# First attention of a hybrid block: exponentials taken from the score bank and transposed, bias rows issued first, a table of PSUM banks and new engine orders

### What is the reference?

```
x = conv_attention(x)      # layernorm, q; strided 7x7 depthwise conv of q gives 64 sample
                           # positions; keys and values from the sampled image;
                           # attn = softmax(q k^T), 8 heads, 256 queries x 64 keys;
                           # z = attn v @ mo_w + mo_b + x; out = gelu(ln(z) @ mlp_w + b) + z
t = t + landmark_attention(ln(t))   # 8 heads, 16 segments of 16 keys, 4 best segments a query
t = t + experts(ln(t))     # queries (8 heads) -> layernorm -> scores against 2 x 64 keys,
                           # top 16 of each, top 16 of their sums, softmax weights,
                           # gelu(t . down[e]) * w, summed over up[e]
```

### What was edited?

The second score product goes. ACT takes the exponentials straight out of the score banks, head by head with the negated maximum as a bias column, into a new buffer `e0`; PE transposes them into P0_0 and P0_1, and ACT copies these out. The splits, the transposes of the maxima, `E0` and its 256 KB of weights go. DVE hands over the maxima of each tile by itself. A bias row is one product of 256 columns, issued at the head of its stage, before the wait for the main operand. Each PE result gets its bank from a written table of digits, over all eight banks. The product buffer `prod` has its sixteen entries outside and the groups inside. All four orders are new; of these the diff shows the parts that the text speaks of.

```diff
 ORDERS = {
-    "tensor": """A1a.0 A1b.0 A2d.0 A3a.0 A3b.0 A3c.0 A4.0 F5a.0 A1a.1 F5b.0 F5c.0 NS.0 F6a.0 A1b.1 F6b.0 F6c.0 F7a.0
-        F7b.0 A2d.1 F8a.0 F8b.0 F9b.0 F9a.0 A3a.1 A3b.1 F9c.0 A3c.1 F8c.0 A4.1 F9d.0 F10a.0 F10b.0 F11a.0 F5a.1
-        F11t.0 A1a.2 F11b.0 F5b.1 F11c.0 F5c.1 F12.0 N0a.0 F6a.1 N0h.0 F6b.1 N0b.0 F6c.1 N0c.0 N0d.0 A1b.2 F7a.1
...
-        F11c.3 N3a.2 F12.3 N0a.3 N0h.3 N0b.3 N0c.3 N0d.3 N4.2 N5a.2 N0e.3 N5b.2 N0f.3 N0g.3 N4.3 N6a.2 N6b.2
-        N3a.3 N5a.3 N5b.3 N6a.3 N6b.3""".split(),
+    "tensor": """A1a.0 A1b.0 A2d.0 A3a.0 A3b.0 A3c.0 A4.0 F5a.0 A1a.1 F5c.0 A1b.1 NS.0 F6a.0 F6b.0 F6c.0 F7a.0 F7b.0
+        F8a.0 F8b.0 A2d.1 F9b.0 F9a.0 F8c.0 A3a.1 A3b.1 F9c.0 A3c.1 A4.1 F9d.0 F10a.0 F10b.0 F5a.1 F11a.0 A1a.2
+        F11t.0 F11b.0 F11c.0 F5c.1 F12.0 N0a.0 F6a.1 N0h.0 F6b.1 A1b.2 N0b.0 F6c.1 N0c.0 N0d.0 N0f.0 F7a.1 F7b.1
...
+        F12.3 N0a.3 N0h.3 N0b.3 N0c.3 N0f.3 N5a.2 N0d.3 N0e.3 N0g.3 N5b.2 N6a.2 N4.3 N6b.2 N3a.3 N5a.3 N5b.3
+        N6a.3 N6b.3""".split(),
+    "scalar": """A0b.0 A1a.0 A2c.0 A2d.0 A3a.0 A1b.0 A3b.0 A3c.0 A4.0 A0b.1 F5b.0 A1a.1 F5c.0 F6b.0 F7a.0 F7b.0 A2c.1
+        F8a.0 F8b.0 A1b.1 A2d.1 F9a.0 A3a.1 A3b.1 A3c.1 A4.1 A0b.2 F8c.0 F10a.0 F10b.0 F11t.0 A1a.2 F11b.0 F5b.1
+        F12.0 F5c.1 N0a.0 F6b.1 N0h.0 N0b.0 N0c.0 F7a.1 F7b.1 N0d.0 F8a.1 F8b.1 A2c.2 F8c.1 N2p.0 A2d.2 F9a.1
+        N0e.0 A3a.2 A3b.2 A3c.2 N2q.0 A1b.2 F10a.1 A4.2 F10b.1 F11t.1 F11b.1 N3a.0 F5b.2 F12.1 F5c.2 N0a.1 N0h.1
...
+        A3a.3 A3b.3 A3c.3 F10a.2 F10b.2 N2q.1 A1b.3 F11t.2 N6a.0 A4.3 F11b.2 F5b.3 N3a.1 F12.2 F5c.3 N0a.2 N0h.2
...
-    "vector": """A0a.0 A2c.0 A3a.0 NB.0 A0a.1 A3a.1 F5a.0 NS.0 F6a.0 F6c.0 A2c.1 F7b.0 F8b.0 F9b.0 F9a.0 F9c.0 F9d.0
-        A0a.2 F5a.1 F11a.0 F11c.0 N0a.0 F6a.1 N0b.0 N0h.0 A2c.2 F6c.1 N0d.0 N1_0.0 N0f.0 F7b.1 N1_1.0 F8b.1
...
-        F11c.2 N3a.1 N3b.1 N0a.2 F6a.3 N0b.2 N0h.2 F6c.3 N0d.2 N1_0.2 N0f.2 F7b.3 N1_1.2 N5a.1 N2a.2 N1_2.2
...
-        N3a.2 N0a.3 N0h.3 N0b.3 N3b.2 N0d.3 N1_0.3 N1_1.3 N5a.2 N1_2.3 N5b.2 N0f.3 N1_3.3 N0g.3 N2a.3 N2b.3
+    "vector": """A0a.0 A2c.0 A3a.0 NB.0 A0a.1 F5a.0 NS.0 F6a.0 F6c.0 F7b.0 A2c.1 F8b.0 F9b.0 F9a.0 F9c.0 A0a.2 F9d.0
+        F5a.1 A3a.1 F11a.0 F11c.0 N0a.0 F6a.1 N0b.0 N0h.0 F6c.1 N0d.0 N1_0.0 F7b.1 N1_1.0 A2c.2 N0f.0 F8b.1
...
+        F11c.2 N3a.1 N0a.2 N0h.2 F6a.3 N0b.2 N3b.1 N0d.2 F6c.3 N1_0.2 N1_1.2 N5a.1 F7b.3 N0f.2 N1_2.2 N2a.2
...
+        N3a.2 N0a.3 N0h.3 N0b.3 N3b.2 N1_0.3 N0d.3 N1_1.3 N1_2.3 N0f.3 N5a.2 N1_3.3 N0g.3 N2a.3 N5b.2 N2d.3
...
-        F6c.0 A2b2.1 F7b.0 A3a.1 A4.1 A0a.2 A0b.2 A2a.2 F11c.0 A2a2.2 A2b.2 N0a.0 A2b2.2 N0h.0 F6c.1 F7b.1 N0f.0
+    "gpsimd": """A0a.0 A3a.0 A0b.0 A2a.0 A2b.0 A4.0 A2a2.0 A0a.1 A0b.1 NS.0 A2a.1 A2a2.1 A2b2.0 F8b.0 F6c.0 F8b.1 A2b.1
+        A2b2.1 F7b.0 A3a.1 A0a.2 A4.1 A0b.2 A2a.2 F11c.0 A2a2.2 N0a.0 A2b.2 F8b.2 N0h.0 F6c.1 A2b2.2 F7b.1 N0f.0
...
+BANKS = """01234567013425670134256013425601734205673673420561734205614205617304265704216045
...
 def place_jobs():
-    turn, count, out = {0: 0, 1: 0}, [0] * 8, {}
+    banks, count, out = "".join(BANKS.split()), [0] * 8, {}
     for s, b in schedule("tensor"):
...
+            k = int(banks[len(out)])
...
+            def bias_rows(o, n):
+
+                mm(o[:, 0:N], ones3[0:3, :], row3(n).unsqueeze(1).broadcast_to([3, NT, C]), start=True, stop=False)
+
...
+                o = take("qimg", b)
+                mm(o[:, 0:N], ones[0:1, :], bq_row[0:1, :].unsqueeze(1).broadcast_to([1, NT, C]), start=True, stop=False)
                 pe.wait_ge(xln_ready, b + 1)
...
-                    mm(o[:, c], xln[:, s, :], A("wq"), start=True, stop=False)
-                    last = mm(o[:, c], ones[0:1, :], bq_row[0:1, :], start=False, stop=True)
+                    last = mm(o[:, c], xln[:, s, :], A("wq"), start=False, stop=(s == NT - 1))
...
             def F5c(b):
-                read_out(pe, "mT", b)
-                for j in range(2):
-                    o = take(f"P0_{j}", b)
-                    for i in range(2):
-                        hp = 2 * j + i
-                        mm(o[:, i * N:i * N + N], kBD0[:, b % 2, 2 * hp:2 * hp + 2, :], qhT[:, b % 2, :],
-                           start=True, stop=False)
-                        last = mm(o[:, i * N:i * N + N], E0[0:3 * H, hp * P:hp * P + P], negMT[0:3 * H, :],
-                                  start=False, stop=True)
-                    done(last, f"P0_{j}", b)
+                banks = [take(f"P0_{j}", b) for j in range(2)]
+                for t in range(NT):
+                    read_out(pe, f"S0_{t}", b)
+                    for hp in range(4):
+                        at = (hp % 2) * N + t * P
+                        last = nc.tensor.transpose(banks[hp // 2][:, at:at + P], e0[:, t, hp * P:hp * P + P], ident)
+                        if t == 1 and hp % 2 == 1:
+                            done(last, f"P0_{hp // 2}", b)
...
             def query(b, t):
                 o = take(f"Q{t}", b)
-                mm(o[:, :], fT[:, b % 2, t * P:t * P + P], WqC[:, :], start=True, stop=False)
-                done(mm(o[:, :], ones3[0:3, :], row3("fbq"), start=False, stop=True), f"Q{t}", b)
+                mm(o[:, :], ones3[0:3, :], row3("fbq"), start=True, stop=False)
+                if t == 0:
+                    read_out(pe, "fT", b)
+                done(mm(o[:, :], fT[:, b % 2, t * P:t * P + P], WqC[:, :], start=False, stop=True), f"Q{t}", b)
...
             def F5b(b):
-                o = full(ac, "mT", b)
-                freed(fn(negMT[0:3 * H, :], o[0:3 * H, 0:N], ACT.Copy), "mT", b)
+                if b >= 1:
+                    full(ac, "P0_0", b - 1)
+                    full(ac, "P0_1", b - 1)
+                for t in range(NT):
+                    ac.wait_ge(negm_ready, NT * b + t + 1)
+                    o = full(ac, f"S0_{t}", b)
+                    for h in range(H):
+                        k = slice(h * NP_, h * NP_ + NP_)
+                        last = fn(e0[:, t, k], o[:, k], ACT.Exp, bias=negM[:, t, h:h + 1])
+                    freed(last, f"S0_{t}", b)
...
-                    freed(fn(PT0[:, 2 * j:2 * j + 2, :], o[:, :].rearrange("p (i n) -> p i n", i=2), ACT.Exp),
+                    freed(fn(PT0[:, 2 * j:2 * j + 2, :], o[:, :].rearrange("p (i n) -> p i n", i=2), ACT.Copy),
...
                 freed(v.tensor_tensor(
-                    prod[:, t, :, :], o[:, :].rearrange("p (g e) -> p g e", g=32),
-                    act[:, t, :, :, :].rearrange("p g q l -> p g (q l)"), ALU.mult), f"G{t}", b)
+                    prod[:, :, t, :, :].rearrange("p l q g -> p g q l"),
+                    o[:, :].rearrange("p (g q l) -> p g q l", g=32, q=4), act[:, t, :, :, :], ALU.mult), f"G{t}", b)
```

More of the change, by code:

```diff
@@ new lines @@
+    "tensor": """A1a.0 A1b.0 A2d.0 A3a.0 A3b.0 A3c.0 A4.0 F5a.0 A1a.1 F5c.0 A1b.1 NS.0 F6a.0 F6b.0 F6c.0 F7a.0 F7b.0
+        F8a.0 F8b.0 A2d.1 F9b.0 F9a.0 F8c.0 A3a.1 A3b.1 F9c.0 A3c.1 A4.1 F9d.0 F10a.0 F10b.0 F5a.1 F11a.0 A1a.2
+        F11t.0 F11b.0 F11c.0 F5c.1 F12.0 N0a.0 F6a.1 N0h.0 F6b.1 A1b.2 N0b.0 F6c.1 N0c.0 N0d.0 N0f.0 F7a.1 F7b.1
+        F8a.1 F8b.1 F8c.1 F9b.1 N0g.0 N0e.0 F9a.1 N4.0 A2d.2 A3a.2 F9c.1 A3b.2 F9d.1 A3c.2 F10a.1 A4.2 F10b.1
+        F11a.1 F5a.2 F11t.1 F11b.1 F11c.1 N3a.0 F12.1 F5c.2 N0a.1 N0h.1 F6a.2 A1a.3 F6b.2 F6c.2 N0b.1 N0c.1
+        N0d.1 N5a.0 N0e.1 F7a.2 N0f.1 F7b.2 N0g.1 N5b.0 F8a.2 F8b.2 A1b.3 F8c.2 F9b.2 F9a.2 F9c.2 A2d.3 N4.1
+        N6a.0 F9d.2 A3a.3 A3b.3 A3c.3 F10a.2 F10b.2 F11a.2 A4.3 F11t.2 N6b.0 F11b.2 F5a.3 F11c.2 N3a.1 F5c.3
+        F12.2 N0a.2 N0h.2 F6a.3 F6b.3 N0b.2 F6c.3 N0f.2 N0c.2 N0d.2 N0e.2 N5a.1 F7a.3 F7b.3 N5b.1 F8a.3 N4.2
+        F8b.3 N0g.2 F8c.3 F9b.3 F9a.3 N6a.1 F9c.3 F9d.3 F10a.3 F10b.3 F11a.3 N6b.1 F11t.3 F11b.3 F11c.3 N3a.2
+        F12.3 N0a.3 N0h.3 N0b.3 N0c.3 N0f.3 N5a.2 N0d.3 N0e.3 N0g.3 N5b.2 N6a.2 N4.3 N6b.2 N3a.3 N5a.3 N5b.3
+        N6a.3 N6b.3""".split(),
@@ new lines @@
+    "scalar": """A0b.0 A1a.0 A2c.0 A2d.0 A3a.0 A1b.0 A3b.0 A3c.0 A4.0 A0b.1 F5b.0 A1a.1 F5c.0 F6b.0 F7a.0 F7b.0 A2c.1
+        F8a.0 F8b.0 A1b.1 A2d.1 F9a.0 A3a.1 A3b.1 A3c.1 A4.1 A0b.2 F8c.0 F10a.0 F10b.0 F11t.0 A1a.2 F11b.0 F5b.1
+        F12.0 F5c.1 N0a.0 F6b.1 N0h.0 N0b.0 N0c.0 F7a.1 F7b.1 N0d.0 F8a.1 F8b.1 A2c.2 F8c.1 N2p.0 A2d.2 F9a.1
+        N0e.0 A3a.2 A3b.2 A3c.2 N2q.0 A1b.2 F10a.1 A4.2 F10b.1 F11t.1 F11b.1 N3a.0 F5b.2 F12.1 F5c.2 N0a.1 N0h.1
+        A0b.3 F6b.2 N0b.1 N0c.1 N0d.1 A1a.3 N4.0 F7a.2 N0e.1 F7b.2 F8a.2 F8b.2 F8c.2 F9a.2 A2c.3 A2d.3 N2p.1
+        A3a.3 A3b.3 A3c.3 F10a.2 F10b.2 N2q.1 A1b.3 F11t.2 N6a.0 A4.3 F11b.2 F5b.3 N3a.1 F12.2 F5c.3 N0a.2 N0h.2
+        F6b.3 N0b.2 N0c.2 N0d.2 N4.1 F7a.3 F7b.3 N0e.2 F8a.3 N4.2 F8b.3 F9a.3 N2p.2 N2q.2 F10a.3 F8c.3 F10b.3
+        N6a.1 F11t.3 F11b.3 N3a.2 F12.3 N0a.3 N0h.3 N0b.3 N0c.3 N0d.3 N0e.3 N2p.3 N2q.3 N6a.2 N4.3 N3a.3 N6a.3""".split(),
@@ new lines @@
+    "vector": """A0a.0 A2c.0 A3a.0 NB.0 A0a.1 F5a.0 NS.0 F6a.0 F6c.0 F7b.0 A2c.1 F8b.0 F9b.0 F9a.0 F9c.0 A0a.2 F9d.0
```

(8 more changed lines are left out.)

107 lines of the change are left out of this document (32 added, 75 removed).

### What did one profiled run look like?

How to read it: one execution, slowest core, us unless ns; L and a number is a source line. 1 busy time by engine, 2 the same in 40 slices (tenths; PEclk the granted TensorE clock), 3 DMA queues, 4 the chain that set the end, 5 groups by cost and what they waited for, 6 DMA issues and landing times.

```text
span 488.6 us, 7765 instructions
## 1 busy us (share of the span) xinstructions
PE 331.7 (68%) x2277; PEld 239.5 (49%) x2277; DVE 360.7 (74%) x2144; ACT 132.1 (27%) x265; POOL 219.2 (45%) x407
## 2 busy tenths in 40 slices
...
DVE  1958128133999999979979987999996798795900
...
DMA packets 1633, 3.76 MB, mean 8 GB/s; under 512 B 180, under 2 KB 1205, under 8 KB 1592
## 3 DMA queue, kind: packets, MB, share of 16 engines
...
HBM read 2.75 MB, written 0.52 MB: 7 GB/s over the span
## 4 chain that ended last, share of the span: by engine, by line
DVE 45%; PE 32%; POOL 12%; ACT 6%; issue 4%; DVEq 0%; ACTq 0%; POOLq 0%
PE bank L844 10%; DVE onehot L1444 5%; DVE cands L1383 4%; PE bank L520 3%; DVE segmax L1208 3%; DVE Sx L1327 3%; DVE i L1333 3%; POOL qrstd L1580 3%; DVE i L1334 3%; DVE c L1380 2%; POOL taps L458 2%; POOL taps L1536 2%; DVE weights L1439 2%; DVE vraw L1330 2%; DVE vraw L1324 2%
## 5 line engine op out<-in xcount | busy, mean ns | idle before, releaser
L844 PE MATMUL bank<-weights,onehot 108*128 108x16 f16 x1024 | 68.8, 216 | 14.9 <-DVE onehot L1444 13.0
L844 PEld LDWEIGHTS bank<-weights,onehot 108*128 108x128 f16 x1024 | 68.4, 177 | 16.4 <-DVE onehot L1444 13.5
L1591 POOL TENSOR_TENSOR inv<-nrm,mhalf 128x16 f32<-128x16 f32 x8 | 24.3, 3038 | 46.1 <-DVE nrm L1340 46.1
L458 POOL TENSOR_TENSOR taps<-qpad,wa 128x128 f32<-128x128 f32 x96 | 36.4, 427 | 7.2 <-ACT qpad L899 7.0
L1654 POOL TENSOR_SCALAR onehot<-eT 108x512 f16<-108x512 uint16 x16 | 30.4, 1902 | 5.6 <-DVE eT L1427 4.8
L1444 DVE TENSOR_SCALAR onehot<-eT 108x512 f16<-108x512 uint16 x112 | 29.4, 343 | 0.0
L1334 DVE FIND_INDEX8 i<-vraw,Sx 128x8 uint16<-128x64 f32 x128 | 29.0, 227 | 0.0
L1333 DVE FIND_INDEX8 i<-vraw,S 128x8 uint16<-128x64 f32 x128 | 28.9, 226 | 0.0
L780 PE MATMUL bank<-KB,qsT 128*128 128x256 f32 x64 | 25.7, 572 | 1.0 <-ACT qsT L1034 0.9
L1580 POOL TENSOR_TENSOR qrstd<-ssq,mhalf 128x8 f32<-128x8 f32 x8 | 17.8, 2219 | 18.3 <-DVE ssq L1292 18.3
L1327 DVE MATCH_REPLACE8 Sx<-vraw,S 128x64 f32<-128x64 f32 x128 | 25.2, 213 | 0.0
...
## 6 DMA issues: line engine op xcount, KB each, us to landing
...
bq_row<-rows_dram SPq DMA_DIRECT2D x1, 0.5 KB
onehot<-rows_dram SPq DMA_DIRECT2D x1, 13.5 KB
```

What stands on the lines that cost most here:

```text
L458: ins = eng.tensor_tensor(tv[:, :, :, ky, kx:kx + n], q, dw[:, ky, kx:kx + n].unsqueeze(1).unsqueeze(1).broadcast_to([P, G8, G8, n]), ALU. ...
L844: last = mm(o[:, g * 16:g * 16 + 16], OHv[:, c * NT + t, g], Rv[:, c, t, g, s], start=(c == 0 and s == 0), stop=(c == NCH - 1 and s == 1))
```

### How fast was the old version?

| | us |
|---|---|
| median of 3 runs (lowest, highest) | 491.87 (490.11, 492.0) |
| the profiled execution, device time | 490.39 |
| its span, first to last instruction | 488.6 |
| DVE busy in it | 360.7 |
| PE busy | 331.7 |
| POOL busy | 219.2 |
| ACT busy | 132.1 |

### What was expected?

VectorE bounds it: waiting in a chain up to about 124 us, then nearly without pause, a chain again at the end. 490.4 - 9.5 (lead) - 1.0 - 3.0 (middle) - 1.0 (last queries) = 475.9, said 476; likeliest 468 to 480, range 464 to 488.

### Faster or slower?

Change in run time: -3.4%.

The changed kernel takes 474.36 us (median of 4 runs, 472.43 to 475.39) where the kernel before took 491.16 (490.11 to 492.0) beside it: a ratio of 0.9656, 95% interval 0.9632 to 0.9681, 16.9 us less. The profiled execution took 472.43, of which 470.6 are its span.

What follows compares the result with a forecast made beforehand.

Steps and rivals of the forecast that it cites:

- Bias rows, 1.45 at the start, 1.0 at the last queries: Bias products run before their main operand arrives: image 0 starts 1.45 us earlier, image 3's last queries gain 1.0.
- First normalisation at 46.6, bounded by the setup: Image 0, first attention: normalisation moves from 52.13 to 46.6 us, when DVE's setup work ends; 5.5 us, bias start included.
- Roots at 51.9 and 59.8: POOL, image 0: roots move from 57.70 and 65.08 us, with image 1's 7.0 us of folds between; lead shrinks to 5.3.
- No idle before the second batch of weights, lead 7.0: Image 0's second attention: eight banks remove 2.20 us of idle, a table load takes 0.5 back; lead 7.0 at its end.
- Queries: first search at 113.6, lead 9.5: Image 0: root before fold; search between 111.1 and 116 by PE's clock, middle 113.6, 10.1 earlier, less 0.6 given back.
- Middle: 1.0 and 3.0, otherwise nothing: Images 2 and 3: spared splits count 1.0 us, gaps closed in image 2's expert part 3.0; other gaps counted as nothing.
- Tail even: Image 3's second key scores, behind image 2's first scatter, come at 410.4 against 405.7 wanted; earlier waits balance this.
- Layout of the products: nothing, bound 1.5: DVE's product writes with a stride of 256 elements might cost up to 1.5 us; nothing was counted.
- Exponentials 4.2 an image: ACT, first attention: sixteen 128x64 exponentials an image cost between 3.5 and 5.0 us; 4.2 taken.
- Rival 3, ACT's block: Sixteen exponentials hold up ACT's later work and DVE waits in each image: 18.4 us lost, total 494.3; chance 0.07.
- Rival 2, PE's clock: Gaps while PE waits for exponentials halve its clock, slowing front products: total 482.4, range 480 to 486; chance 0.17.
- Table loads, DVE's work: ACT needs 12 table loads instead of 16, worth nothing; DVE is busy some 357 us.

Runs made afterwards that it cites:

- b_bias: Kernel before with only the bias rows issued first: 488.12 us, ratio 0.9921 to the kernel before.
- a_setup: Changed kernel with part of DVE's setup moved behind image 0's first-attention sum, POOL's roots earlier, image 1's sampling later: 471.07 us, ratio 0.9585 to the kernel before.
- a_oldattn: Changed kernel with the old first attention (second score product, splits) back under the new orders: 481.05 us, ratio 0.9773 to the kernel before.
- a_pool_old: Changed kernel with POOL's root for image 0's first query tile put back behind image 2's first fold: 474.31 us, ratio 0.9633 to the kernel before.
- a_tail: Changed kernel with image 3's second query tile normalised before its first search, its key scores ahead of image 2's first scatter: 471.14 us, ratio 0.9593 to kernel before.
- a_exp2: Changed kernel with every first-attention exponential issued twice, once into an unread buffer: 482.97 us, ratio 0.9842 to the kernel before.
- b_attn: Kernel before with only the new first attention, old orders, bias rows and product layout kept: 490.45 us, ratio 0.9975 to the kernel before.

### Why was the prediction right, and where its terms were off?

It said 476 with 468 to 480 as its likeliest case; the time is 474.36, 16.9 less than before where its sum took off 14.5, and the sign and the main mechanism, a lead won before the first search and kept, are as it said. By its own steps:

- **Bias rows, 1.45 at the start, 1.0 at the last queries.** 1.74 at the image copy; the second term was not measured by itself. Undersized as a whole: alone the edit is worth 3.9 for the 2.5 of the two terms (b_bias).
- **First normalisation at 46.6, bounded by the setup.** 45.82 with no idle time before it, and 41.74 when 4.75 us of the setup go elsewhere (a_setup): shown. The attention's own result, which the prediction put at about 46, is there at 41.35; it mattered little, because the setup ends later. But that the attention is what lets the normalisation come there is only part of it: with the old attention under the new orders it is 47.48, with the bias rows alone 47.29, both in executions in which PE's products there took 0.70 a pair. About half of the attention's gain at the first search lies in image 1, where PE no longer spends 5.9 us ahead of the queries (a_oldattn), a place to which the prediction gave no price of its own.
- **Roots at 51.9 and 59.8.** 50.66 and 58.67, with the 7.1 of folds between them: leads of 7.0 and 6.4 for 5.8 and 5.3.
- **No idle before the second batch of weights, lead 7.0.** The idle is gone; the lead there is 10.0. The 3.0 beyond the forecast are all that the lead at the search has beyond its own.
- **Queries: first search at 113.6, lead 9.5.** 111.54 and 12.2. This step by itself adds 2.2 for the 2.5 forecast. PE's two query products took 2.08 each, the lower level (0.50 granted from 98 to 102), for which the prediction had 116: that price was too high, and taking the middle of two levels came close by luck. What hides PE's longer products was not tested. The order of the root and the fold, which the prediction names as the cause, is worth nothing by itself (a_pool_old), because the second tile's queries bound the search.
- **Middle: 1.0 and 3.0, otherwise nothing.** The lead grows from 12.2 to 18.4 up to image 3's first search, 6.2 for 4.0, in the fastest of the four executions; with a_pool_old's trace, whose code there is the same, it grows from 11.7 to 15.6, by 3.9. So the term is right within what executions differ by. How much of it is splits and how much closed gaps was not separated.
- **Tail even.** 18.4 at image 3's first search, 18.0 at the end; the wait for the second key scores 4.50 for the 4.7 worked out. That a wait so long stood open there was also the place for a gain (a_tail).
- **Layout of the products: nothing, bound 1.5.** This term was mis-sized, bound included: 0.38 us a product, 3.0 in all, of which by the ratios some 1.6 reach the time of the changed kernel.
- **Exponentials 4.2 an image.** 3.38, under the lower bound of 3.5, since they overlap: each is at least 306 ns long and takes 211 of the row. The page "ScalarE: Activation LUTs" of the Trainium skill, section "What ACT_TABLE_LOAD costs", which the prediction weighed, gives an estimate of 3.9: its formula's estimate for one such exponential is 333 ns, within the rows' 306 to 433, but its overlap of about 93 ns is too small for this run of sixteen.
- **Rival 3, ACT's block.** It did not decide, but what the prediction set against it was too easy: roughly four fifths of the time added are paid (a_exp2), and in image 1 the block is some tenths from costing.
- **Rival 2, PE's clock.** The front products did run at the lower level, as it said. But the cause that it named is not borne out: with the second score product back (a_oldattn) PE is busy throughout from 96.7 to 102.6 and reads 0.50 all the same.
- **Table loads, DVE's work.** 12 for 16, and 356.8 for "some 357", the latter by two errors: 3.9 of splits gone and 2.9 of products added, with other rows 2.9 shorter.

That the sum came within 2.4 us of the gain is in part luck, since errors of both signs stand in it: the lead at the search gave 2.7 more than counted and the middle up to 2.2, the 3.0 of the layout were left out, and the profiled executions flatter the change by about 1. Alone, the attention gives 1.2 and the bias rows 3.9; all but the attention gives 11.1, all 16.9. Attention and the rest together are worth 4.6 more than each by itself (the errors of the three ratios leave 2 to 7), and the reason, as far as the traces show it, is that the old orders hold a second bound right behind the one that an edit lifts (ACT's copies in b_attn, POOL's fold in b_bias).
